# Summing the sliding-window mask inside the scores' contraction, with per-head keys and four transfers each for q and k

### What is the reference?

```python
def local_attention(q, k, v):
    ...
    bk2, bv2 = (look(bk), look(bv))          # the block before, and the own block
    ...
    mask = (it < jb) | (it > jb + w) | (jb == -1)
    sim = jnp.einsum('bhwie,bhwje->bhwij', bq, bk2) * QK_SCALE
    sim = jnp.where(mask, -jnp.finfo(sim.dtype).max, sim)
    attn = jax.nn.softmax(sim, -1)
    out = jnp.einsum('bhwij,bhwje->bhwie', attn, bv2)
```

### Which lines change?

The other head's 64 rows of q, which held zeros, now hold a one-hot selector of the token's place within two windows, and the same rows of k hold the mask for each place (0 or -1e30); so the contraction over 128 rows gives the score plus its mask in one sum, and the mask matmul is gone. The keys are then stored per head (`kh`), and the selector and mask rows are loaded once. q and k are placed by four transfers each, one for a head, with the two halves of a dimension interleaved in the rows. The row shift is issued ahead of the placements and not between them. The squares `fsq` move into the tile `gg`, to make room. (A renaming in the list of semaphores, the arguments and three waits on the constants are left out.)

```diff
@@ -97,7 +97,7 @@
 
 def program(nc, x, params, lparams, w_tk, w_tv, w_tr, w_ck, w_cv, w_cr, wqkv, wo, w1, w2,
             gwq, gwk, gwv, gwg1, gwg2, gwg, gwo, router_t, ew1, ew2,
-            rot, blocks, ident, mask, out):
+            rot, blocks, ident, seen_q, seen_k, out):
     ctx = ExitStack()
     with ctx:
         def sem(name):
...
@@ -115,15 +115,13 @@
         ident_s = sbuf("ident_s", 128)
         blocks_s = sbuf("blocks_s", 128)
         mean_s = sbuf("mean_s", 128)
-        identb = sbuf("identb", 128, BF16)
-        maskb = sbuf("maskb", 2 * 512, BF16)
         consts = sbuf("consts", 4)
         wq_hi = sbuf("wq_hi", 3 * INNER, F32R)
         wq_lo = sbuf("wq_lo", 3 * INNER, F32R)
         xs_hi = [sbuf(f"xs_hi{x}", WIN + T, F32R) for x in range(2)]
         xs_lo = [sbuf(f"xs_lo{x}", WIN + T, F32R) for x in range(2)]
         xraw = sbuf("xraw", T)
-        ARENA = 38300
+        ARENA = 39340
         arena = sbuf("arena", ARENA)
         at = [0]
 
...
@@ -155,8 +153,9 @@
 
 
 
-        qbd = take(2 * 2 * 2 * T).rearrange("p (s p2 h t) -> p s p2 h t", s=2, p2=2, h=2)
-        kb = take(2 * 2 * (WIN + T)).rearrange("p (s p2 t) -> p s p2 t", s=2, p2=2)
+
+        qh = take(2 * 2 * 2 * T).rearrange("p (s p2 h t) -> p s p2 h t", s=2, p2=2, h=2)
+        kh = take(2 * 2 * 2 * (WIN + T)).rearrange("p (s p2 h t) -> p s p2 h t", s=2, p2=2, h=2)
         vflat = take(2 * 2 * 4 * GD)
 
         vb = vflat.rearrange("p (s o m d) -> p s o m d", s=2, o=2, m=4)
...
@@ -175,8 +174,10 @@
         rc = take(2 * UW).rearrange("p (s w) -> p s w", s=2)
 
 
-        xf, fxc, fsq = take(T), take(T), take(T)
+        xf, fxc = take(T), take(T)
         gg = take(3 * T).rearrange("p (j t) -> p j t", j=3)
+
+        fsq = gg[:, 0, :]
         hh = take(3 * T).rearrange("p (j t) -> p j t", j=3)
 
 
...
@@ -303,21 +302,19 @@
                 sp.dma_start(w2_s[:, 0:2, :], w2[layer, 0:256, :].rearrange("(k p) c -> p k c", p=128)).then_inc(w2_in, 16)
                 sp.dma_start(w2_s[0:FF - 256, 2, :], w2[layer, 256:FF, :]).then_inc(w2_in, 16)
 
-            def place(i, pair):
-                if i == Q:
-                    sp.wait_ge(z["qbd_zero"], 1)
+            def place(i):
 
 
                 pi = i // 2
                 need(sp, p["scale_dve"], i + 1)
-                for a in range(2):
-                    if i % 2 == K:
-                        sp.dma_start(kb[64 * a:64 * a + 64, pi % 2, pair, WIN:], kst[64 * pair:64 * pair + 64, a, :]) \
-                            .then_inc(k_in, 16)
-                        continue
+                for pair in range(2):
                     for h in range(2):
-                        to, of = 64 * a + HALF * h, 64 * pair + HALF * h
-                        sp.dma_start(qbd[to:to + HALF, pi % 2, pair, h, :], qst[of:of + HALF, a, :]).then_inc(q_in, 16)
+
+                        to, of = slice(64 * h, 64 * h + 64), slice(64 * pair + HALF * h, 64 * pair + HALF * h + HALF)
+                        if i % 2 == K:
+                            sp.dma_start(kh[to, pi % 2, pair, h, WIN:], kst[of, :, :]).then_inc(k_in, 16)
+                        else:
+                            sp.dma_start(qh[to, pi % 2, pair, h, :], qst[of, :, :]).then_inc(q_in, 16)
 
             def shift_values(pi):
                 need(sp, p["v_out"], 2 * pi + 2)
...
@@ -363,16 +360,19 @@
             sp.wait_ge(z["padded"], 1)
             sp.wait_ge(s["ln_out"], after(1))
             shift_tokens(0)
+            sp.wait_ge(z["first_zero"], 1)
+            for h in range(2):
+                rows = slice(64 - 64 * h, 128 - 64 * h)
+                sp.dma_start(qh[rows, :, :, h, :], seen_q).then_inc(z["seen_in"], 16)
+                sp.dma_start(kh[rows, :, :, h, :], seen_k).then_inc(z["seen_in"], 16)
             for un in range(FIRST, LAST):
                 n, u, i, pi = un // UNITS, un % UNITS, un + 4, un // 2
                 if u == 0 and 0 <= n + 1 < ROWS and n + 1:
                     shift_tokens(n + 1)
-                if 0 <= i - 1 < 2 * NG:
-                    place(i - 1, 0)
                 if u == 1 and 0 <= n - 1 < ROWS:
                     shift_row(n - 1)
                 if 0 <= i - 1 < 2 * NG:
-                    place(i - 1, 1)
+                    place(i - 1)
                 if un % 2 and 0 <= pi + 1 < NG:
                     shift_values(pi + 1)
                 load_weights(n, u)
...
@@ -516,20 +516,19 @@
             def scores(un):
                 pi, hf = un // 2, un % 2
                 need(pe, p["sub_dve"], un)
+                if un == 0:
+                    pe.wait_ge(z["seen_in"], 16 * 4)
                 if hf == 0:
+                    need(pe, q_in, 64 * (pi + 1))
                     need(pe, k_in, 64 * (pi + 1))
-                    need(pe, q_in, 128 * (pi + 1))
-                first = un % UNITS % 2 == 0
                 for wl in range(UW):
                     t0 = (hf * UW + wl) * WIN
                     at_ = 64 * slot(wl)
                     for hd in range(GH):
-                        pe.matmul(bank[5][WIN * hd:WIN * hd + WIN, at_:at_ + 64],
-                                  qbd[:, pi % 2, hd // 2, hd % 2, t0:t0 + WIN],
-                                  kb[:, pi % 2, hd // 2, t0:t0 + 2 * WIN],
-                                  start=(wl == 0), stop=False)
-                pe.matmul(bank[5][:, :], identb[:, :], maskb[:, 0:512] if first else maskb[:, 512:1024],
-                          start=False, stop=True).then_inc(p["s_mm"], 1)
+                        mm = pe.matmul(bank[5][WIN * hd:WIN * hd + WIN, at_:at_ + 64],
+                                       qh[:, pi % 2, hd // 2, hd % 2, t0:t0 + WIN],
+                                       kh[:, pi % 2, hd // 2, hd % 2, t0:t0 + 2 * WIN], start=True, stop=True)
+                mm.then_inc(p["s_mm"], 1)
 
             def turn(un):
 
...
@@ -916,6 +915,7 @@
 
             def centred_square(m):
                 need(act, p["fxc_dve"], m + 1)
+                need(act, p["hh_dve"], 3 * m)
                 act.activation(fsq, fxc, ACT.Square).then_inc(p["fsq_act"], 1)
 
             def row_rstd(m):
...
@@ -1110,10 +1110,8 @@
             dve.wait_ge(z["padded"], 1)
             dve.wait_ge(z["zeroed"], 1)
             dve.wait_ge(z["x_copied"], B)
-            dve.wait_ge(z["const_in"], 64)
-
-            dve.tensor_copy(identb[:, :], ident_s[:, :])
-            dve.tensor_copy(maskb[:, :], maskf)
+            dve.wait_ge(z["const_in"], 16 * 3)
+
 
             link(dve.tensor_scalar(wfull, wfull, col(P_W), None, ALU.add))
 
...
@@ -1202,7 +1200,7 @@
             dve.wait_ge(z["cm_done"], B)
 
 
-            dve.memset(kb[:, :, :, 0:WIN], 0.0)
+            dve.memset(kh[:, :, :, :, 0:WIN], 0.0)
             dve.memset(vb[0:WIN, :, 1, 0, :], 0.0)
             dve.memset(pts, 0.0)
             dve.memset(xf[64:128, 0:1], 0.0).then_inc(z["first_zero"], 1)
...
@@ -1445,7 +1443,7 @@
                 pi, kind = i // 2, i % 2
                 need(pool, p["rot_dve"], i + 1)
                 if kind == Q:
-                    need(pool, q_in, 128 * pi)
+                    need(pool, q_in, 64 * pi)
                 else:
                     need(pool, k_in, 64 * pi)
                 dst = qst if kind == Q else kst
...
@@ -1547,8 +1545,6 @@
             for g, part in ((0, KQ), (1, KQ), (0, V), (2, KQ), (1, V), (3, KQ), (2, V), (3, V)):
                 split_weights(0, g, part)
             tokens_lo(0)
-            pool.wait_ge(z["cm_done"], B)
-            pool.memset(qbd, 0.0).then_inc(z["qbd_zero"], 1)
             for un in range(FIRST, LAST):
                 n, u, i = un // UNITS, un % UNITS, un + 4
                 if u == 2 and 0 <= n + 1 < ROWS:
...
@@ -1607,17 +1603,16 @@
     return np.ascontiguousarray(np.tile(tabs.transpose(2, 0, 1), (GH, 1, 1)))
 
 
-def masks():
+def seen():
 
     import numpy as np
-    q = np.arange(128)[:, None] % WIN
-    k = np.arange(2 * WIN)[None, :]
-    seen = np.where(k < WIN, q <= k, q >= k - WIN)
-    m = np.where(seen, 0.0, -1e30)
-    unit = np.tile(m, (1, UW))
-    first = unit.copy()
-    first[:, 0:WIN] = -1e30
-    return np.concatenate([first, unit], axis=1).astype(np.float32)
+    q, t = np.arange(64)[:, None], np.arange(T)[None, :]
+    which = (t % (2 * WIN) == q).astype(np.float32)
+    t = np.arange(-WIN, T)[None, :]
+    block, k = t // WIN, t % WIN
+    hidden = np.where(block % 2 == q // WIN, k > q % WIN, k < q % WIN) | ((block < 0) & (q < WIN))
+    keys = np.where(hidden, -1e30, 0.0).astype(np.float32)
+    return np.repeat(which[:, None, :], 4, axis=1), np.repeat(keys[:, None, :], 4, axis=1)
 
 
 def kernel(**inputs):
```

More of the change, by code:

```diff
@@ L194, in program @@
         rwx = rwflat.rearrange("p (b t) -> p b t", b=B)
-        maskf = rwflat[:, 0:2 * 512]
         m_run = take(B * (T + 1)).rearrange("p (b t) -> p b t", b=B)
@@ L269, in program @@
                   "hb_pool h2_pool acc_pool ckh_act "
```

(9 more changed lines are left out.)

### What did one profiled run look like?

One profiled execution on the slowest core, in us unless ns is written; L12 is line 12 of the kernel. 1 busy time (PEld: TensorE's weight loads), 2 busy tenths in 40 slices (PEclk: granted clock), 3 DMA queues, 4 the chain that ended last, 5 costly groups with the idle time before them and its releaser, 6 DMA issues.

```text
span 1996.7 us, 59326 instructions
## 1 busy us (share of the span) xinstructions
PE 1852.0 (93%) x24176; PEld 1235.3 (62%) x24176; DVE 1537.5 (77%) x2329; ACT 1345.4 (67%) x2323; POOL 1247.5 (62%) x1109
## 2 busy tenths in 40 slices
PE   6167899999999999999999999999999999889997
PEld 2024666666666766666666666666666667426774
DVE  3755787888888878788877878877888888358997
ACT  4344777778677777778776777777677777464443
POOL 0864675786666866668765687666786666104764
PEclk9679999999999999999999999999999999898999
DMA  4001444444554444544445444454444444110000
GB/s 130 0 0 40 113 125 122 107 109 121 129 129 100 105 119 120 134 113 109 116 117 130 100 107 118 104 134 114 111 107 126 111 105 103 44 50 1 1 1 22
DMA packets 115256, 187.12 MB, mean 94 GB/s; under 512 B 26158, under 2 KB 44204, under 8 KB 114860
## 3 DMA queue, kind: packets, MB, share of 16 engines
q1 hardware_dynamic: 114988, 183.32, 36.3%
HBM read 21.76 MB, written 1.05 MB: 11 GB/s over the span
## 4 chain that ended last, share of the span: by engine, by line
PE 71%; DVE 8%; POOL 6%; issue 5%; SPq 5%; DMA 3%; ACT 3%; DVEq 0%; POOLq 0%; ACTq 0%
PE bank L556 8%; PE bank L527 8%; PE bank L567 6%; PE bank L500 6%; SPq L320 4%; PE bank L475 4%; PE bank L477 4%; PE bank L476 3%; PE bank L539 3%; PE bank L591 3%; PE bank L608 3%; PE bank L600 3%; DVE arena L1216 3%; PE bank L531 2%; PE bank L735 2%
## 5 line engine op out<-in xcount | busy, mean ns | idle before, releaser
L1216 DVE SCALAR_TENSOR_TENSOR arena<-bank,arena 128x512 f32<-128x512 f32 x768 | 531.2, 734 | 125.6 <-POOL arena L1453 88.8
L1457 POOL TENSOR_TENSOR arena<-arena 128x512 f32<-128x512 f32 x192 | 200.5, 1044 | 446.7 <-DVE arena L1251 446.7
L908 ACT ACTIVATE arena<-bank 64x512 f32<-64x512 f32 x384 | 227.5, 592 | 120.2 <-PE bank L539 117.5
L556 PEld LDWEIGHTS bank<-arena 128*64 128x64 f32 x6144 | 194.8, 138 | 129.8 <-issue 125.0
L1452 POOL TENSOR_TENSOR arena<-arena 128x512 f32<-128x512 f32 x192 | 256.6, 1336 | 21.0 <-DMA arena<-arena 20.7
L1442 POOL TENSOR_TENSOR arena<-arena 128x512 f32<-128x512 f32 x192 | 246.3, 1283 | 25.7 <-ACT arena L884 25.5
L914 ACT ACTIVATE arena<-bank 128x512 f32<-128x512 f32 x192 | 114.4, 596 | 209.0 <-PE bank L556 208.6
L1241 DVE TENSOR_REDUCE arena<-bank 128x8 f32<-128x512 f32 x192 | 131.9, 687 | 150.4 <-PE bank L531 150.2
L1453 POOL TENSOR_TENSOR arena<-arena 128x512 f32<-128x512 f32 x192 | 246.6, 1284 | 0.0
L1235 DVE SCALAR_TENSOR_TENSOR arena<-bank,arena 128x1024 f32<-128x1024 f32 x192 | 233.0, 1213 | 0.9 <-ACT bank L891 0.9
L527 PE MATMUL bank<-arena 128*32 128x64 f32 x12288 | 213.7, 222 | 14.0 <-issue 12.4
(11 more groups left out here) (244 smaller groups left out, 3759.2 us busy)
## 6 DMA issues: line engine op xcount, KB each, us to landing
arena<-arena SPq DMA_DIRECT2D x768, 64.0 KB, 2.0
arena<-arena SPq DMA_DIRECT2D x384, 128.0 KB, 2.9
arena<-arena SPq DMA_DIRECT2D x96, 384.0 KB, 3.5
arena<-in_wqkv SPq DMA_DIRECT2D x36, 256.0 KB, 4.3
arena<-arena SPq DMA_DIRECT2D x96, 96.0 KB, 3.5
arena<-in_wo SPq DMA_DIRECT2D x6, 512.0 KB, 4.7
xraw<-xres SPq DMA_DIRECT2D x24, 128.0 KB
arena<-xres SPq DMA_DIRECT2D x24, 128.0 KB, 2.3
```

What stands on the lines that cost most here:

```text
L556: mm = pe.matmul(o[:, j // 2, :, j % 2, :], vb[:, pi % 2, 1 - j % 2, 2 * hf + j // 2, DH * hd:DH * hd + DH], pts[:, j, :, WIN * hd:WIN * h ...
L908: ins = act.activation(pts[rows, :, k, :], bank[6][rows, :].rearrange("p (j c) -> p j c", j=4), ACT.Copy)
L1216: return dve.scalar_tensor_tensor(t4[:, o, :], bank[a][:, :], lp[:, i // 2 // GROUPS // B, gain:gain + 1], rot_s[:, at_ + t, :], ALU.mult, ...
```

### How long did it take before?

| what | before |
|---|---|
| median of 3 runs | 1998.07 us (1994.74 to 2001.02) |
| profiled execution, its own time | 1998.51 us |
| its span in the profile | 1996.7 us |
| TensorE matmul busy | 1852.0 us (93%) |
| VectorE busy | 1537.5 us (77%) |
| ScalarE busy | 1345.4 us (67%) |
| GpSimd busy | 1247.5 us (62%) |
| chain that ended last, by engine | PE 71%; DVE 8%; POOL 6%; issue 5%; SPq 5%; DMA 3%; ACT 3% |

### What happened to the run time?

The edit saved 2.3% of the run time.

The changed kernel takes 1949.68 us (median of 4 runs, 1949.18 to 1952.6), beside 1998.03 us before: a ratio of 0.9766, with a 95% interval of 0.975 to 0.9782. Its profiled execution took 1950.11 us, with a span of 1948.3 us. The span is 48.4 us shorter: the first score matmul starts 2.0 us earlier (186.4 instead of 188.4 us), the stretch from there to the start of the last unit's scores is 48.4 us shorter (1475.3 instead of 1523.7 us), and what follows is 2.1 us longer (286.7 instead of 284.6 us).

The account below looks back on a forecast made before the run. The prediction took TensorE's own instruction chain in the attention layers as the bound: 1998 - 42 (mask matmul) - 3 (transfers and row shift) + 2 (loads at the start) = 1955 us, 8 times in 10 between 1938 and 1975.

Parts of the forecast that it names:

- 42 and 3: Forecast savings: 42 us for the mask matmul out of TensorE's units, 3 us for fewer transfer issues plus the row shift.
- 0.22 us for each of 192 units: TensorE's mask matmul, priced by starts: 192 x 0.22 = 42 us saved, at most 192 x 0.32 = 61 us.
- named as a risk: First transpose's weight load, hidden under the mask matmul, may come partly to light; hence 0.22 us was taken, not 0.32.
- with nothing between: Attention layers, slices 6 to 34: TensorE busy 90% or more, its scores, mask, transposes and projections following one after another.
- GpSimd's 20.7 us of waits for placements: GpSimd's rotation waits 20.7 us in all for placements; the forecast said little of that reaches TensorE.
- 3 us with the row shift: Saving counted for q/k placement with four fewer issues per pair and the row shift issued ahead, together 3 us.
- a help to the row's mean: Row shift issued ahead of the placement helps its mean; counted within the 3 us for both.
- The 2 us that were to be lost at the start: About 2 MB of selectors and key masks load ahead of the first q, against a dropped q memset: 2 us lost.
- The strongest rival to slower: Score matmuls: a pair's heads no longer share a key read, 58 us more, near 2013 us; slower given 0.05.
- The 1.4 us of the forecast: A unit's score matmuls, growing from 1.10 to about 1.4 us if TensorE had shared the key read.

### Why was the prediction right in sum, and not in its terms?

**The time.** 1955 us was forecast, with 1938 to 1975, and 1949.68 measured. The main cause is double, and the two parts are nearly equal: the mask matmul out of TensorE's stream, and q placed by four transfers and not eight, so that TensorE waits less for what is queued behind q. (A unit is one round of TensorE's work, for half of a row's tokens and four heads: 8 units in each of 24 rows, 192 in all.) With the mask matmul put back as zeros the changed kernel took 1975.2 us, so its removal is worth 25.5 us there; with only the transfers changed the old kernel took 1976.1 us, 21.6 us less than the 1997.75 us beside it. Together that is 47 of the 48 us. The forecast had 42 and 3.

**The mask, mis-sized.** The forecast took 0.22 us for each of 192 units, 42 us. TensorE was rightly seen as the limit, and the score matmuls did stay at 1.10 us. But the mask matmul had hidden a weight load of the transposes: without it the transposes and their loads start together, and the way from there to the projection grew from 0.36 to 0.41 us. This was named as a risk, yet not taken off. It leaves about 0.17 us in seven of eight units. The sixth unit of each row lost only 0.02 to 0.03 us: there a feed-forward matmul needs a row that GpSimd finishes, and in the changed kernel it started 0.10 us after GpSimd's end, where with the zeros put back it came 0.55 us after (medians of 20 rows). So GpSimd's end now sets that unit. Seven eighths of 192 times 0.17 would be 29 us. From this go 3.3 us of waits, as TensorE stood still for 7.7 us between 230 and 1640 us in the changed kernel and for 4.4 with the zeros; that comes near the measured 25.5.

**The transfers, missed.** The forecast let TensorE's instructions follow one another "with nothing between", said that little of GpSimd's 20.7 us of waits for placements reaches TensorE, and counted 3 us with the row shift. This step failed: the transfers alone were worth 21.6 us, and the kernel before already had 20.2 us of waits of TensorE between 230 and 1640 us. The forecast looked at the reader of the staging tile and not at what stands behind q in SyncE's queue. From the first q issue to the last took 5.16 us with eight transfers and 1.88 us with four; behind them go the loads of w1 and the k that the scores two units later need. In the trace before, k was issued right behind the 341 KB of w1, and in one row of each of the last five layers TensorE stood still, for up to 2.54 us, until the last k transfer had landed. With the transfers alone changed, its waits ahead of the scores between 230 and 1640 us fell from 10.4 to 3.1 us, those for GpSimd's probabilities from 4.5 to 1.4, and all its waits there from 20.2 to 6.0.

Two of the five stops (2.54 and 2.07 us) also cost clock. Behind the longer one the granted clock of a stretch of 20.4 us was 0.92, with 3.4 us of it at 1.2 GHz and the rest at 2.4, where the next stretch had 1.00:

```profile
1040.60:1061.00 20.40, 17.86 (x303) 13.04 (x304) 14.02 (x22) 12.28 (x21) 11.37 (x10) 0.92 0.58 152
1061.00:1080.00 19.00, 19.00 (x254) 12.97 (x254) 15.01 (x23) 16.77 (x28) 11.71 (x11) 1.00 0.54 132
```

(windows of the kernel before; the number ahead of the DMA share is the granted clock). The same place in the changed kernel kept 1.00. Of the 21.6 us the waits are 14.2; two stretches of 3.4 us at half the clock cost some 3.4 us more, by estimate; the rest is not accounted for. The new layout of rows by itself does not bring the gain: with it and eight q transfers the kernel took 2007.6 us. In that form the packets also took more of the engines' time (40.6% against 36.3%), so what the number of issues alone is worth stays open; that it makes k go out earlier is shown by SyncE, which waited for k's data 89 times between 230 and 1640 us with four q transfers, and 41 times before.

The Trainium skill, "DMA: Bandwidth & Descriptors", section "Issuing engines are not separate DMA queues", calls the sequencer's time to start a transfer "usually small relative to the DMA itself". Here it was not: a 64 KB transfer landed 2.0 us after the start of its issue, of which the issue on SyncE took 0.59 us (medians), and eight of them took 5.16 us from the first issue to the last.

**The row shift, wrong in sign.** The row shift is two transfers that copy a finished row, half of it moved by one token, for the feed-forward part. The forecast counted the shift's place ahead of the placements as a help to the row's mean. TensorE's 2.4 us of waits ahead of that mean did go; but alone, with eight q transfers, the new place cost 12.5 us (2010.3 us), since q then waits for the row's residual, and the waits ahead of the scores grew from 10.4 to 14.7 us. With four transfers it does no harm that shows: the changed kernel with zeros for a mask, which has the new order, took 1975.2 us, and the old kernel with the new transfers, in the old order, 1976.1 us.

**The selectors and masks, a little wrong.** The 2 us that were to be lost at the start were not: the first scores began 2.0 us earlier. The stretch after the last unit's start took 2.1 us more; why was not tried.

**The strongest rival to slower** was that heads which no longer share keys make the score matmuls slower. They took 1.10 us before and after, 221 to 222 ns for one record. The 1.4 us of the forecast rested on no row.

**The parts help each other.** In the old kernel, with its eight q transfers, the mask matmul was worth 18 us (1979.6 us without it); with four transfers it was worth 25.5. With late transfers TensorE's saved time turned partly into longer waits (24.7 instead of 20.2 us between 230 and 1640 us). So the split depends on the order: with the mask matmul taken out first it is 18 us, and some 30 us for the rest of the change.

### What carries over to other kernels?

When an engine is 99% busy and the chain runs through it, price a removed instruction by the start-to-start distance and take off what it had hidden, here a weight load (0.23 us became 0.17). Look, too, where another engine is next in line: in one unit of eight GpSimd left 0.02 us of those 0.17. Then read the queue that feeds the engine in program order: fewer issues of the same bytes can be worth as much as the removed work (22 beside 25 us), because a transfer queued behind them, and not they themselves, ends the wait. And try two parts of a change apart as well as together: one that moves a wait can be worth more once the other is in, or cost time alone (the row shift, 12.5 us).

### What did the runs show of the hardware that I had not expected?

A stop of TensorE of 2.54 us was followed by 3.4 us at 1.2 GHz, which brought the granted clock of the 20.4 us behind it to 0.92; the stops of 1.06, 1.62 and 1.93 us in the same kernel were followed by none. Length alone does not tell: in the kernel without its mask matmul a stop of 1.96 us was followed by such a stretch and one of 2.12 us was not. The kernel with the new transfers alone had the full clock throughout from 230 to 1640 us. And cutting each placement of q, 128 KB from 32 partitions, into two of 64 KB from 16 partitions made the queue's packets take 40.6% of the engines' span instead of 36.6%, with the same bytes moved. The number of packets is not the reason: the kernel before, with the same 114988 packets, had 36.3%.
